# First attention's inputs in buffers of their own, filled half a batch ahead, with the weight preparation moved into the first steps and the norms without copies

## The diff under test

- Q and K of the first attention, the parts, the normed input, the remainders and the turned input get one set of tiles of their own (`queries`, `keys`, `early`, `rests`, `xturn`) for both streams; they are no longer shared with the local attention of a stream. New waits order the streams on that set: the transfers of batch b wait for the last exponential of batch b-1 (`ex_r`).
- The cut that turns the list of steps is moved: `load`, `center`, `spread`, `scale` and `proj` of a stream's next batch stand behind `kheads` and `wscore` of its last layer. Lists (`PLACES`, `TURNS`) and the PSUM bank list are new.
- The block ahead of the batches is gone. Its loads are issued in one sequence with five semaphores, its matmuls, copies and products stand inside the first steps of batch 0.
- Norms: ScalarE no longer copies the centred input; VectorE multiplies the PSUM result by the scale and the reciprocal deviation in one operation. The additive modulation goes through the projections as a bias (`added`) for n = 0 and is added by ScalarE, VectorE and GpSimd for n = 1. For n = 2 and 3 the norm multiplies the uncentred input, and W1 is centred once in the first steps.
- `preload_act_table_set(GELU)` stands ahead of the wait for the first `hid`.

```diff
-    cut = out.index(("pturn", DEPTH - 1, NP2 - 1, 1)) + 1
-    first = {("pturn", DEPTH - 1, NP2 - 1, 1): [("load",)], ("wctx", DEPTH - 1, NP2 - 1): [("center", 0)],
-             ("wout", DEPTH - 1): [("spread", 0), ("scale", 0)], ("scale", 1 + DEPTH): [("proj", 0), ("proj", 1)]}
-    between = [(0, name) for name in first[out[cut - 1]]]
+    cut = out.index(("qkv", DEPTH - 1, 0)) + 1
+    first = {("kheads", DEPTH - 1, 2): [("load",)], ("kheads", DEPTH - 1, 3): [("center", 0)],
+             ("wscore", DEPTH - 1, 0): [("spread", 0), ("scale", 0)], ("wscore", DEPTH - 1, 1): [("proj", 0), ("proj", 1)]}
+    between = []
...
-        K = [sb(f"K{s}", [P, NP2 * T]) for s in range(S2)]
+
+        queries, keys = sb("queries", [P, NP2 * T]), sb("keys", [P, NP2 * T])
+        early = sb("early", [P, 4 * T])[:, :]
+        rests = sb("rests", [P, 2, T])
+        xT1 = sb("xturn", [P, T])[:, :]
...
-        Q1 = [a[:, :].bitcast(BF16).rearrange("p (h n) -> p h n", n=T) for a in Q]
-        K1 = [a[:, :].bitcast(BF16).rearrange("p (h n) -> p h n", n=T) for a in K]
+        Q1, K1 = (a[:, :].bitcast(BF16).rearrange("p (h n) -> p h n", n=T) for a in (queries, keys))
         V1 = [a[:, 0:NT * H1 * 16].rearrange("p (t h c) -> p t h c", t=NT, c=16) for a in V]
...
-        xT1 = [a[:, 2 * T:3 * T] for a in flat]
+        parts = [early[:, i * 256:(i + 1) * 256].bitcast(BF16) for i in range(6)]
+        y1, sq1, rs1 = early[:, 3 * T:4 * T], early[:, 0:T], early[:, T:2 * T]
...
-                pe.wait_ge(loaded, 16 * LOADS)
...
-                sp.wait_ge(setup_dve, 12)
-                sp.wait_ge(setup_act, 5)
-                for s in range(S2):
-                    sp.dma_start(xn[s][:, :, :], x_v[s]).then_inc(x_in[s], 16)
...
                     if kind == "load":
                         bank, full = banks.take(pe, (b, "xT"), [xt_r.at(b, 1)])
                         pe.wait_ge(*x_in.at(b, 16))
+                        if b == 0:
+                            pe.wait_ge(ld_const, 16)
+                            pe.wait_ge(zeroed, BANKS // 2)
+                            pe.wait_ge(filled, 2 + 2 * S2)
                         transposes(bank, lambda t: xn[s][:, t, :]).then_inc(full, 1)
+                        if b == 0:
+                            bank, full = banks.take(pe, "narrow", [(prep_act, 3)])
+                            pe.wait_ge(ld_kv, 16 * 4)
+                            pe.wait_ge(ld_cond, 16 * 2)
+                            pe.transpose(bank[0:32, 0:P], dkv, ident)
+                            pe.transpose(bank[:, P:P + B], cnat, ident[0:B, 0:B]).then_inc(full, 1)
...
-                        pe.matmul(bank, mean, (sq if n else sq1)[s], start=True, stop=True).then_inc(full, 1)
...
+                        if b == 0 and n == 0:
+                            bank, full = banks.take(pe, "added", [(prep_act, 6)])
+                            pe.wait_ge(prep_act, 5)
+                            pe.wait_ge(prep_dve, 6)
+                            for i, w in enumerate((Wq, Wk, Wv)):
+                                mm = pe.matmul(bank[:, i * B:(i + 1) * B], w[:, :], mod[:, 0, :], start=True, stop=True)
+                            mm.then_inc(full, 1)
...
+                            bank, full = banks.take(pe, ("centred", g), [(prep_act, 8 + 2 * g)], 2)
+                            pe.wait_ge(prep_dve, 14 + g)
+                            for j in range(2):
+                                mm = pe.matmul(bank[:, j * T:j * T + HID], centre, W1[:, g, j * HID:(j + 1) * HID], start=True, stop=True)
+                            mm.then_inc(full, 1)
...
                     if kind == "load":
-                        act.activation(xT1[s], banks.wait(act, (b, "xT")), ACT.Copy).then_inc(xt_r[s], 1)
+                        if b:
+                            act.wait_ge(*keep_r.at(b - 1, 1))
+                            act.wait_ge(*sq_r[0].at(b - 1, 1))
+                        act.activation(xT1, banks.wait(act, (b, "xT")), ACT.Copy).then_inc(xt_r[s], 1)
+                        if b == 0:
+                            act.wait_ge(filled, 2 + 2 * S2)
+                            bank = banks.wait(act, "narrow")
+                            act.activation(dkvT, bank[0:32, 0:P], ACT.Copy).then_inc(prep_act, 1)
+                            act.activation(cT, bank[:, P:P + B], ACT.Copy).then_inc(prep_act, 1)
+                            act.activation(ce, bank[:, P:P + B], ACT.Exp, scale=-1.0).then_inc(prep_act, 1)
                     elif kind == "center":
                         n, = a
                         bank = banks.wait(act, (b, "xc", n))
-                        act.activation(y[s][:, :] if n else y1[s], bank, ACT.Copy).then_inc(xc_r[n][s], 1)
-                        act.activation((sq if n else sq1)[s], bank, ACT.Square).then_inc(sq_r[n][s], 1)
+                        if n == 0 and b:
+                            act.wait_ge(*spread_r.at(b - 1, SPREADS))
+                        act.activation((sq[s] if n else sq1), bank, ACT.Square).then_inc(sq_r[n][s], 1)
+                        if b == 0 and n == 0:
+                            bank = banks.wait(act, "factors")
+                            act.activation(Wk[:, :].rearrange("p (r d q) -> p r d q", r=2, d=D1),
+                                           bank[:, 0:P].rearrange("p (q r d) -> p r d q", r=2, d=D1), ACT.Copy).then_inc(prep_act, 1)
+                            act.activation(Wv[:, :], bank[:, P:2 * P], ACT.Copy).then_inc(prep_act, 1)
...
                     elif kind == "proj":
                         i, = a
-                        act.activation(parts[s][3 * i], banks.wait(act, (b, "qk", i)), ACT.Copy).then_inc(hi_r[s], 1)
+                        bank = banks.wait(act, (b, "qk", i))
+                        if b < S2:
+                            act.wait_ge(prep_act, 6)
+                        act.activation(parts[3 * i], bank, ACT.Identity, bias=added[:, i, b:b + 1]).then_inc(hi_r[s], 1)
...
                     elif kind == "hid":
                         l, c = a
                         c0, cn_ = CH[c]
+                        if c == 0:
+                            act.preload_act_table_set(GELU)
+                            if b < S2:
+                                act.wait_ge(prep_dve, 13)
                         bank = banks.wait(act, (b, "gate", l, c))
...
                         if shift == 0:
-                            act.wait_ge(*ym_r.at(b, 2))
+                            act.wait_ge(*y_r[1].at(b, 1))
+                            act.activation(hs[s][0:D2, :], y[s][0:D2, :], ACT.Identity,
+                                           bias=mod[0:D2, 3, b:b + 1]).then_inc(hsa_r[s], 1)
                         else:
                             act.wait_ge(*hres_r.at(b, shift))
-                        act.activation(hs[s][0:D2, :], hT[s][0:D2, :], ACT.Copy).then_inc(hsa_r[s], 1)
+                            act.activation(hs[s][0:D2, :], hT[s][0:D2, :], ACT.Copy).then_inc(hsa_r[s], 1)
...
+                    if kind == "load" and b == 0:
+                        dve.wait_ge(filled, 2 + 2 * S2)
+                        dve.wait_ge(ld_kv, 16 * 4)
+                        dve.tensor_copy(Wq[:, :].rearrange("p (r d q) -> p r d q", r=2, d=D1),
+                                        wq_raw.rearrange("p (q r d) -> p r d q", r=2, d=D1)).then_inc(prep_dve, 1)
+                        dve.wait_ge(prep_act, 3)
...
+                    elif kind == "scale":
                         n, = a
                         dve.wait_ge(*rs_r[n].at(b, 2 * max(n, 1)))
-                        dve.wait_ge(*xc_r[n].at(b, max(n, 1)))
-                        src = y[s][:, :] if n else y1[s]
-                        dve.tensor_tensor(src, src, (rs if n else rs1)[s], ALU.mult).then_inc(y_r[n][s], 1)
                         if n < 2:
-                            dve.wait_ge(*y_r[n].at(b, max(n, 1)))
-                            if n == 1 and b >= S2:
-                                dve.wait_ge(*stored.at(b, 0))
-                            dst = hT[s][:, :] if n else y1[s]
-                            dve.tensor_scalar(dst, src, mod[:, 3 * n + 1, b:b + 1], mod[:, 3 * n, b:b + 1], ALU.mult,
-                                              ALU.add).then_inc(ym_r[s], 1)
+                            if b < S2:
+                                dve.wait_ge(prep_dve, 6)
+                            if n == 0 and b:
+                                dve.wait_ge(*v1_r.at(b - 1, 1))
+                                dve.wait_ge(*res_r.at(b - 1, 2))
+                                dve.wait_ge(*hi_r.at(b - 1, 2))
+                            dve.scalar_tensor_tensor(y[s][:, :] if n else y1, banks.wait(dve, (b, "xc", n)), mod[:, 3 * n + 1, b:b + 1],
+                                                     (rs[s] if n else rs1), ALU.mult, ALU.mult).then_inc(y_r[n][s], 1)
+                        else:
```

(151 more changed lines are left out.)

278 lines of the change are left out of this document (93 added, 185 removed), and 16 rows, old and new, of the table PLACES.

## What the kernel has to compute

```python
mod = (silu(c) @ wmod).reshape(16, 6, 1, 128)
sa, ca, ga, sb, cb, gb = (mod[:, i] for i in range(6))
ga, gb = (sign(g) * max(abs(g), 0.25) for g in (ga, gb))
h = layernorm(x) * (1 + ca) + sa
q, k, v = h @ W_UQ, (h @ W_DKV) @ W_UK, (h @ W_DKV) @ W_UV
x = x + ga * (softmax(causal(q k^T / sqrt(8))) v) @ W_O      # first attention
h = layernorm(x) * (1 + cb) + sb
f = h
for l in range(2):
    q, k, v = split(shift_token(f) @ wqkv[l])
    q, k = rotary_xpos(l2norm(q) * q_scale[l], l2norm(k) * k_scale[l])
    f = f + local_attention(q, k, v) @ wo[l]
    a, g = split((layernorm(shift_token(f)) * ln_g[l] + ln_b[l]) @ w1[l] + b1[l])
    f = f + (a * gelu(g)) @ w2[l] + b2[l]
x = x + gb * f
```

## Baseline

| | |
|---|---|
| time, median of 3 runs | 2326.05 us (2325.42 to 2328.76) |
| the profiled execution: time, span | 2326.8 us, 2325.0 us |
| TensorE (PE) busy | 2014.4 us (87%), granted clock 0.96 of full speed on average |
| ScalarE (ACT) busy | 1621.1 us (70%) |
| VectorE (DVE) busy | 1537.0 us (66%) |
| GpSimd (POOL) busy | 819.2 us (35%) |
| chain that ended last, by engine | PE 46%, ACT 19%, SPq 14%, DVE 10%, issue 4%, DMA 3%, POOL 2% |

### One profiled run, no edit

The page is one execution under the profiler, slowest core; times in us unless marked ns, Lnnn a source line. Parts: engine busy times, 40 slices in busy tenths (PEclk is TensorE's granted clock), DMA queues, the critical chain, the costliest instruction groups (busy, mean ns, idle before and its releaser), DMA issues.

```text
span 2325.0 us, 55552 instructions
## 1 busy us (share of the span) xinstructions
PE 2014.4 (87%) x22090; PEld 1121.9 (48%) x22090; DVE 1537.0 (66%) x2425; ACT 1621.1 (70%) x4007; POOL 819.2 (35%) x764
## 2 busy tenths in 40 slices
PE   3499889798998989899798998989899898989966
PEld 2245545445454544545455454545545454454534
DVE  2476676666867666676666677676667766667643
ACT  2277848677686867868586785868678586776844
POOL 1024505235251533525144251524425152352422
PEclk9699989999999999999999999999999999999988
DMA  3300120302011020201202020020202003020100
GB/s 109 60 2 17 45 31 22 54 18 53 7 44 32 22 54 18 53 7 40 36 17 54 22 45 15 22 54 18 54 16 49 18 17 54 18 49 7 33 5 21
DMA packets 63259, 76.19 MB, mean 33 GB/s; under 512 B 10778, under 2 KB 58004, under 8 KB 60948
## 3 DMA queue, kind: packets, MB, share of 16 engines
q1 hardware_dynamic: 63004, 72.64, 14.9%
HBM read 9.17 MB, written 4.19 MB: 6 GB/s over the span
## 4 chain that ended last, share of the span: by engine, by line
PE 46%; ACT 19%; SPq 14%; DVE 10%; issue 4%; DMA 3%; POOL 2%; DVEq 0%; POOLq 0%; ACTq 0%
SPq L1064 12%; PE ps L530 7%; PE ps L620 5%; ACT pr L827 4%; PE ps L709 4%; PE ps L645 4%; ACT pr L789 4%; PE ps L646 3%; DMA K<-Kf 3%; PE ps L655 3%; PE ps L549 3%; PE ps L718 3%; PE ps L727 2%; PE ps L545 2%; ACT pr L800 2%
## 5 line engine op out<-in xcount | busy, mean ns | idle before, releaser
L1027 POOL TENSOR_TENSOR pr<-pr 128x1024 f32<-128x1024 f32 x128 | 302.5, 2363 | 635.5 <-DVE pr L937 635.5
L895 DVE TENSOR_REDUCE nm<-ps 128x2 f32<-128x256 f32 (+2 forms) x384 | 316.4, 861 | 139.0 <-PE ps L549 136.7
L1044 POOL TENSOR_TENSOR pr<-pr,shares 128x512 f32<-128x512 f32 x192 | 200.8, 1049 | 425.7 <-DVE shares L969 425.7
L827 ACT ACTIVATE pr<-ps,wb,inv 128x128 f32<-128x128 f32 x768 | 340.9, 469 | 13.5 <-DVE wb L954 13.3
L789 ACT ACTIVATE pr<-ps 128x1024 f32<-128x1024 f32 x320 | 312.1, 1030 | 26.5 <-PE ps L549 20.7
L545 PE MATMUL ps<-cb 64*64 64x256 bf16 (+1 forms) x2560 | 180.5, 271 | 132.7 <-DMA K<-Kf 103.8
L530 PE MATMUL ps<-cf,pr 128*128 128x128 f32 x1792 | 266.5, 281 | 25.1 <-POOL pr L1037 9.6
L530 PEld LDWEIGHTS ps<-cf,pr 128*128 128x128 f32 x1792 | 204.5, 142 | 146.9 <-issue 89.0
L930 DVE TENSOR_TENSOR pr<-ps,rot 128x1024 f32<-128x1024 f32 x128 | 156.4, 1222 | 101.6 <-ACT pr L800 100.4
L545 PEld LDWEIGHTS ps<-cb 64*64 64x64 bf16 x2560 | 74.0, 106 | 295.3 <-issue 156.7
L800 ACT ACTIVATE pr<-ps 128x1024 f32<-128x1024 f32 x128 | 131.2, 1025 | 104.3 <-DVE scr L939 75.4
(11 more groups left out here) (150 smaller groups left out, 4100.7 us busy)
## 6 DMA issues: line engine op xcount, KB each, us to landing
pr<-V SPq DMA_DIRECT2D x32, 512.0 KB, 4.6
Q<-Kf SPq DMA_DIRECT2D x224, 64.0 KB
K<-Kf SPq DMA_DIRECT2D x224, 64.0 KB
pr<-V SPq DMA_DIRECT2D x32, 384.0 KB, 6.2
xn<-in_L_attn_x SPq DMA_DIRECT2D x16, 256.0 KB, 2.8
out<-hT SPq DMA_DIRECT2D x16, 256.0 KB, 2.2
Q<-mT SPq DMA_DIRECT2D x128, 4.0 KB
Wqkv<-in_L_ffn_wqkv SPq DMA_DIRECT2D x1, 1536.0 KB
```

Of the source, the lines that this page charges most:

```text
L827: ins = act.activation(P2[s][2 * (p % 3) + r][:, o:o + P], bank[:, r * T + o:r * T + o + P], ACT.Exp, scale=inv[s][:, t, h:h + 1], bias=wb ...
L895: ins = dve.tensor_reduce(nm[s][:, qt, h:h + 2], src[:, :, o:o + (qt + 1) * P], AX_X, ALU.max, negate=True)
L1027: pool.tensor_tensor(t1[s][t % 3], t1[s][t % 3], t2[s], ALU.add).then_inc(sum_r[s], 1)
L1044: pool.tensor_tensor(part, part, share, ALU.mult).then_inc(part_r[s], 1)
```

## Forecast, written ahead of the run

The prediction took TensorE to bound the kernel, busy 2014 of 2325 us. Terms of -81, -30, -25 and -10 us sum to -146 us, 2180 us; with about 25 us taken back, 2205 us, range 2155 to 2265 us.

## Timing with the edit

The edit saved 5.1% of the run time.

The kernel after takes 2207.42 us (median, 2205.39 to 2209.87) beside 2326.61 us before: a ratio of 0.9487, 95% interval 0.9471 to 0.9504, or 119 us less. The span of the profiled execution went from 2325.0 to 2207.2 us.

What follows compares the result with a forecast made beforehand.

Steps and rivals of the forecast that it cites:

- The wait for K: First score matmul's wait for the last K part, 14 later batches: transfers issued well over half a batch earlier, -81 us.
- The clock: TensorE after each wait for K: clock 0.91 against 1.00, 2.5 us a batch, about -30 us if the gap closes.
- The start: Ahead of the first score matmul: split semaphores let first transposes run some 30 us earlier; estimated -25 us.
- The norms: Removed copies shorten each norm but are mostly hidden under the other stream: -10 us.
- What comes back: Both streams share one set and engines work in order: removed waiting returns on ScalarE and VectorE, about 25 us.
- The strongest way to the other side: Shared set delays projections, then the queue delays edge rows, costing more than 81 us: about 2345 us; slower given 0.05.

## Review

### Why the forecast of 2205 us came out near the 2207 us measured, and which of its steps did not hold

**The wait for K: right in size, wrong in the reason.** The forecast took 81 us off for the wait of the first score matmul of each batch for the last transfer to K, over 14 batches. In the 13 batches between the first and the fourteenth store of the output, which correspond in both kernels, it fell from 77.2 to 6.2 us. This, with the clock, is the main cause of the measured outcome: with 8 of the 14 K transfers left out of the kernel before from the third batch on (that part of the result is then not computed) and nothing else changed, it took 2244.1 us, 86 us less, of the 119 us that the whole change gives. But the forecast said that the transfers would go out well over half a batch earlier, and this step failed. They go out 35.0 us ahead of the first score matmul in place of 25.5 us, in a batch of 130 us. The Q and K tiles were free early enough. What the first Q transfer of a batch waited for was ScalarE's first part of q:

```profile
729.74 2.89 ACT L726 ACTIVATE pr<-ps 128x1024 f32<-128x1024 f32 x3
768.43 0.69 ACT L696 ACTIVATE early<-ps,added 128x512 bf16<-128x512 f32 x1 [2.28 <-PE ps L470]
```

The last exponential of the batch before (L726) ended at 732.6 us, the part of q (L696) at 769.1 us, and the transfer went out at 769.2 us. PE had run the projection to q at 767.4 us without a wait in front of it. So the place of the projection in the list of steps sets the lead in this batch, not the tiles. Between the projection to q and PE's arrival at the first score matmul lie 35 us of PE's time now (767.4 to 802.6 us) in place of 24 us (821.0 to 844.8 us in a batch of before), and that is just enough: in the kernel after, 6 of the 13 batches still wait for K, up to 1.6 us. When 12 small transfers were put ahead of K's with everything else kept, so that K's went out 10 us later, the kernel took 2278.0 us, 71 us more.

**The clock: right in size.** The forecast gave 30 us for the clock that each wait costs (its own 2.5 us a batch would make 35 us in 14 batches). PE's busy time in the 13 batches fell by 30.1 us on practically the same matmuls, and the mean granted clock rose from 0.97 to 0.99. The windows of the kernel before around one wait show it (range, length, busy of PE, PEld, DVE, ACT, POOL, then the granted clock):

```profile
840.00:846.00 6.00, 4.31 (x81) 3.24 (x80) 4.50 (x9) 6.00 (x29) 3.33 (x4) 1.00 0.57 104
846.00:852.00 6.00, 0.98 (x13) 0.62 (x14) 0.01 (x1) 2.19 (x9) 0.00 (x0) 0.72 0.34 68
852.00:858.00 6.00, 6.00 (x88) 4.61 (x87) 4.71 (x9) 1.38 (x5) 2.10 (x2) 0.71 0.01 3
858.00:864.00 6.00, 5.62 (x108) 3.90 (x105) 5.93 (x10) 1.46 (x3) 0.00 (x0) 1.00 0.01 3
```

PE idles for 6.3 us, the clock is granted in part only, and the next 6 us, in which PE is busy throughout, still have 0.71 on average. The two kernels in which only this wait was moved agree: with K transfers left out of the kernel before, the wait fell by 62.0 us and busy time by 23.0 us, and with K's transfers put later in the kernel after, the wait rose by 31.8 us and busy time by 23.5 us. The wait for K is not alone in this: with the norms' copies put back into the kernel after, busy time rose by 16.0 us though no wait for K was left. The Trainium skill, page "TensorE: Matmul & The Clock Gate", section "What's actually happening", says that the throttled state is the default and that activity releases it; the windows above agree, with 0.72 and 0.71 around the idle time and 1.00 away from it.

**The start: right, a little low.** The forecast gave 25 us. It took the row at 78.6 us for the first score matmul; that row (L585) is the product of the values, and the first score matmul stands just ahead of it, at 77.2 us. It moved from 77.2 to 46.3 us and the first store from 325.5 to 295.2 us, 30 us. Holding PE's first work back until the last load had landed, with all else of the change kept, cost 28.5 us at the end, so what is won at the start is carried through. As forecast, the 28 transfers of batch 0 still follow all loads on one queue, but the loads are not what PE waits for: the queue has issued them by 24.8 us, the projection to q has ended at 22.4 us, and the 28 issues then last from 25.0 to 43.6 us. PE waits 12.0 us for the last of them.

**The norms: mis-sized, and this is the term of the sum that failed.** The forecast called the removed copies mostly hidden under the other stream and gave 10 us for them. With the copies and the separate multiplications put back into the kernel after, it took 2257.0 us, 49.5 us more. The copy on ScalarE stood ahead of the square that PE's next matmul of the norm waits for: PE waited 14.5 us for that square in the 13 batches then, and 0.3 us without the copies. Rows that hinted at it were there: in the 13 batches of the kernel before PE waited 16.3 us for that square, 11.3 us for the scaled input of the projections and 11.1 us for the input of the first layer, 38.7 us in all, and the forecast did not add them up.

**What comes back: 25 us forecast, and two errors met.** Idle time of PE other than the wait for K did not fall with the norms; it rose from 94.6 to 102.4 us, because as these waits went others of the same size came (14.9 us for the logarithm of the norm on ScalarE, 12.5 us for the scaled input of the hidden layer on VectorE). The last two batches took 5.7 us more. So 71.0 and 30.1 us were won and 7.9 us given back in the 13 batches, 30.3 us won ahead of them and 5.7 us lost behind them: 117.8 us between the two profiled executions. The forecast's two terms, 10 us won and 25 us given back, make 15 us given back, and the 7.9 and 5.7 us measured make 13.6 us. If the norms are worth the 49.5 us that their copies cost, some 63 us came back (an estimate from these two numbers), so both terms were too small and cancelled. That the total came out within 2.4 us is luck in this part.

**The strongest way to the other side: it did not come.** The forecast feared that the shared tiles would hold the projections back behind the other stream's last exponential and that the queue would then delay the edge rows of the running attention. In the batch above, the last exponential of the batch before ended 36.6 us before the first Q transfer went out, and PE's waits for the edge rows in Q come to 4.4 us in the 13 batches, 0.4 us at most.

The parts do not add. Leaving K transfers out in the old order gave 86 us; putting the norms' copies back and holding the start back in the new order cost 49.5 and 28.5 us. That makes 164 us, against 119. Each was measured with the rest at one end of the change, and they overlap: with the copies back, the wait for K was gone altogether. How the new order of the steps would do with the old norms made to fit it, and whether the larger share of the 49.5 us belongs to the norms or to an order that counts on them, stays open, since no such order was tried. The early loading of the GELU table was not tried by itself either.

### What to carry to other kernels

A wait of the bounding engine can be worth more than its length in the waits' list: here 31.8 us of waiting for one transfer cost 50.5 us over 13 batches, 23.5 us of them slower matmuls. To end such a wait, look at both ends of the interval, when the transfer is issued and when its consumer gets to it; some 10 us more between them were enough, and half a batch was not needed. Short operations of another engine that stand ahead of the one a matmul waits for are not hidden because that engine is free on average: look at the rows of waits that they feed. The sum of these rows is a hint and not a size: here the 38.7 us of them went all but 0.5 us and more other idle time came in their place, while putting the operations back cost 49.5 us.

### What the runs showed of the hardware that had not been expected

In one batch the last of the 14 K transfers of 64 KB had landed 4.5 us after the last was issued before (the issues end at 846.5 us, the matmul that waits starts at 851.0 us), and 12.2 us after it in the kernel after (791.9 and 804.2 us). In the other batches that wait it is 2.4 to 8.6 us before and 10.8 to 12.3 us after. In the kernel after, the two copies of V, 512 and 384 KB, are issued between Q's transfers and K's, and in that stretch they take 8.9 and 10.8 us to land, beside 4.4 and 7.1 us in the stretch of before, where they go ahead of both. The earlier place in the program was so paid back in part by a later landing.

The opposite was seen when 12 transfers of 8 KB were put ahead of K's, behind V: K's were then issued 10.2 us later, but counted from the first Q transfer they landed after 35.1 to 37.6 us, in place of 33.6 to 35.0 us, so only some 2 us later. In the kernel after, then, the moment of K's issue is not what sets its landing. The Trainium skill, page "DMA: Bandwidth & Descriptors", section "HWDGE ordering", says that descriptors of one queue are consumed in ring order on each DMA engine; both landings of K behind V agree with that, but no run moved V's copies by themselves, so V as the cause is not shown.
